# Attention block: the values' product in Strassen's form, and the softmax sums' reciprocals over a 128x4 table

### Which function is being tuned?

```python
h = _group_norm(x, gn_w, gn_b)                       # 32 groups
qkv = jnp.einsum('bchw,oc->bohw', h, qkv_w) + qkv_b[None, :, None, None]
q, k, v = jnp.split(qkv, 3, axis=1)
...                                                  # each reshaped to (b, n, c)
attn = jax.nn.softmax(jnp.einsum('bnc,bmc->bnm', q, k) * scale, axis=-1)
h = jnp.einsum('bnm,bmc->bnc', attn, v)
...
h = jnp.einsum('bchw,oc->bohw', h, proj_w) + proj_b[None, :, None, None]
return x + h
```

### What was edited?

V's values are made from seven block products of 256 columns for each of four row tiles (28 per batch), with partial sums that ScalarE copies from one PSUM bank to another and that VectorE adds. The constant operands pv grow from six to seven pairs of blocks. V's parts become ready in 12 pieces, eight of 256 and four of 512 columns, and the outputs' matmuls wait for them. The reciprocals are taken over a 128x4 table: SyncE moves one row of the sums to 128 partitions, VectorE inverts it, and SyncE takes it through DRAM back to 128 equal rows.

```diff
-    V_BANKS = [0, 3, 2, 1, 4, 7, 6, 5]
+    V_ORDER = [(0, P1), (1, P1), (0, P7), (0, P6), (1, P7), (1, P6), (0, P2), (1, P2), (0, P5), (1, P5),
+               (0, P4), (1, P4), (0, P3), (1, P3)]
+    V_PARTS = [("c11", 0), ("c11", 1), ("c12", 0), ("c12", 1), ("low", 0), ("low", 1),
+               ("c11", 2), ("c11", 3), ("c12", 2), ("c12", 3), ("low", 2), ("low", 3)]
...
-        pv_hi, pv_lo = sb("pv_hi", [P, 6, C], F32R), sb("pv_lo", [P, 6, C], F32R)
-        sb("pad", [P, 2, C])
+        pv_hi, pv_lo = sb("pv_hi", [P, 7, 2, HC], F32R), sb("pv_lo", [P, 7, 2, HC], F32R)
...
-        def product(bank, lhs, rhs, first, last, seeded=False):
+        def product(bank, lhs, rhs, first, last, seeded=False, cs=slice(0, CH)):
...
-            nc.tensor.matmul(ps[:, bank, :], lh, rh, start=first, stop=False, skip_group_check=seeded)
+            nc.tensor.matmul(ps[:, bank, cs], lh, rh, start=first, stop=False, skip_group_check=seeded)
...
-            def v_tile(m):
...
-                ms = slice(m % 4 * P, (m % 4 + 1) * P)
-                left, right = ((P1, P2), (0, 2)) if m < 4 else ((P5, P4), (0, 4))
-                for k in range(2):
-                    for t in range(2):
-                        mm = product(V_BANKS[m], (h_hi[:, left[k], t, ms], h_lo[:, left[k], t, ms]),
-                                     (pv_hi[:, right[k] + t, :], pv_lo[:, right[k] + t, :]),
-                                     k == 0 and t == 0, k == 1 and t == 1)
+            def v_product(r, i, p):
...
+                if p == P6:
+                    pe.wait_ge(v_seed, at(b, 8, 4 * r + i + 1))
+                if p == P5:
+                    pe.wait_ge(v_seed, at(b, 8, 4 * r + 2 + i + 1))
+                if p == P3:
+                    pe.wait_ge(v_add, at(b, 8, 4 * r + i + 1))
+                what = {P1: "a", P2: "a", P6: "u", P5: "u", P3: "u", P4: "y", P7: "e"}[p]
+                ms = slice(s * P, (s + 1) * P)
+                for t in range(2):
+                    mm = product(s_bank(i, what), (h_hi[:, p, t, ms], h_lo[:, p, t, ms]),
+                                 (pv_hi[:, p, t, :], pv_lo[:, p, t, :]), p in (P1, P7) and t == 0,
+                                 t == 1, seeded=True, cs=slice(0, HC))
                 mm.then_inc(v_mm, 1)
...
+            def v_seed_u(r, i):
...
+                nc.scalar.activation(ps[:, s_bank(i, "u"), 0:HC], ps[:, s_bank(i, "a"), 0:HC],
+                                     ACT.Copy).then_inc(v_seed, 1)
...
             def inverted(ch):
-                dve.wait_ge(sum_all, at(b, 2, ch + 1))
-                nc.vector.reciprocal(tot[:, ch, :], tot[:, ch, :]).then_inc(inverse, 1)
+                dve.wait_ge(spread, at(b, 32, 16 * (ch + 1)))
+                nc.vector.reciprocal(few[:, ch, :], few[:, ch, :]).then_inc(few_inv, 1)
...
+            def v_c22(r, i):
+                dve.wait_ge(v_mm, at(b, VN, V_MM[r, i, P5]))
+                dve.wait_ge(v_out7, at(b, 4, 2 * r + i + 1))
+                low = res[:, 2 * r + i, :]
+                nc.vector.tensor_tensor(low[:, HC:C], ps[:, s_bank(i, "u"), 0:HC], low[:, 0:HC],
+                                        ALU.add).then_inc(v_add, 1)
...
+        def sums_inverted(sp, b, ch):
+            sp.wait_ge(sum_all, at(b, 2, ch + 1))
+            sp.dma_start(few[:, ch, :], tot[0:1, ch, :].rearrange("o (p k) -> o p k", p=P)).then_inc(spread, 16)
+            sp.wait_ge(few_inv, at(b, 2, ch + 1))
+            sp.dma_start(sums_way[ch].rearrange("(p k) -> p k", p=P), few[:, ch, :]).then_inc(few_out, 16)
+            sp.wait_ge(few_out, at(b, 32, 16 * (ch + 1)))
+            sp.dma_start(tot[:, ch, :], sums_way[ch].partition_broadcast(P)).then_inc(inverse, 16)
```

More of the change, by code:

```diff
@@ L89, in group_norm_attention @@
     O_EV = {**{j: j + 1 for j in range(CT)}, **{CT + j: CT + k + 1 for k, j in enumerate(O_ORDER)}}
-    V_BANKS = [0, 3, 2, 1, 4, 7, 6, 5]
+    V_ORDER = [(0, P1), (1, P1), (0, P7), (0, P6), (1, P7), (1, P6), (0, P2), (1, P2), (0, P5), (1, P5),
+               (0, P4), (1, P4), (0, P3), (1, P3)]
+    VN = 2 * len(V_ORDER)
+    V_MM = {(r, *ip): r * len(V_ORDER) + k + 1 for r in range(2) for k, ip in enumerate(V_ORDER)}
+    V_PARTS = [("c11", 0), ("c11", 1), ("c12", 0), ("c12", 1), ("low", 0), ("low", 1),
+               ("c11", 2), ("c11", 3), ("c12", 2), ("c12", 3), ("low", 2), ("low", 3)]
+    VPN = len(V_PARTS)
+    V_AT = {p: i + 1 for i, p in enumerate(V_PARTS)}
     Q = NT // 2
@@ L149, in group_norm_attention @@
         ha, hm, hb = (sb(n, [P, CT]) for n in ("ha", "hm", "hb"))
+        few = sb("few", [P, 2, CH // P])
+        sums_way = [nc.dram_tensor(f"sums_way{ch}", [CH], F32, kind="Internal").ap() for ch in range(2)]
         wm_keep = [nc.dram_tensor(f"wm_keep{k}", [P, 7 * C], F32, kind="Internal").ap() for k in range(2)]
-        pv_keep = [nc.dram_tensor(f"pv_keep{k}", [P, 6 * C], F32, kind="Internal").ap() for k in range(2)]
+        pv_keep = [nc.dram_tensor(f"pv_keep{k}", [P, 7 * C], F32, kind="Internal").ap() for k in range(2)]
         x_in, small_in = sem("x_in"), sem("small_in")
@@ L173, in group_norm_attention @@
         p_hid, p_lod, summed, sum_all, inverse = (sem(n) for n in ("p_hid", "p_lod", "summed", "sum_all", "inverse"))
+        spread, few_inv, few_out = sem("spread"), sem("few_inv"), sem("few_out")
         v_mm, v_hid, v_lod = sem("v_mm"), sem("v_hid"), sem("v_lod")
+        v_seed, v_out7, v_add = sem("v_seed"), sem("v_out7"), sem("v_add")
         o_mm, o_ev = sem("o_mm"), sem("o_ev")
@@ L219, in s_bank, with v_part @@
             return 4 * i + "auye".index(what)
+        def v_part(part, s):
+            if part == "low":
+                return res[:, s, :], (4 + s, slice(0, C))
+            if part == "c11":
+                return ps[:, s_bank(s % 2, "a"), 0:HC], (s, slice(0, HC))
+            return ps[:, s_bank(s % 2, "u"), 0:HC], (s, slice(HC, C))
         def one_batch(view, b, js, ns):
@@ L316, in h_sums @@
             dve.wait_ge(h_full, at(b, CT, CT))
+            if not (isinstance(b, int) and b == 0):
+                dve.wait_ge(v_lod, at(b, VPN, 0))
             nc.vector.tensor_tensor(hsum, A21, A22, ALU.add).then_inc(h_sum, 1)
@@ L346, in h_rest @@
             h_lo_half(dve, b, P3)
-        def product(bank, lhs, rhs, first, last, seeded=False):
+        def product(bank, lhs, rhs, first, last, seeded=False, cs=slice(0, CH)):
             (lh, ll), (rh, rl) = lhs, rhs
-            nc.tensor.matmul(ps[:, bank, :], lh, rh, start=first, stop=False, skip_group_check=seeded)
-            nc.tensor.matmul(ps[:, bank, :], lh, rl, start=False, stop=False, skip_group_check=seeded)
-            return nc.tensor.matmul(ps[:, bank, :], ll, rh, start=False, stop=last, skip_group_check=seeded)
+            nc.tensor.matmul(ps[:, bank, cs], lh, rh, start=first, stop=False, skip_group_check=seeded)
+            nc.tensor.matmul(ps[:, bank, cs], lh, rl, start=False, stop=False, skip_group_check=seeded)
+            return nc.tensor.matmul(ps[:, bank, cs], ll, rh, start=False, stop=last, skip_group_check=seeded)
         WQ, WK, WV, WPT = range(4)
@@ L360, in group_norm_attention, with quarter @@
         POOL_TILES = 2
-        pk_hi = [ob[:, 0:2, :], res[:, 0:2, :], xs_b[:, 0, :].rearrange("p (t c) -> p t c", t=2)]
-        pk_lo = [res[:, 2:4, :], ob[:, 2:4, :], xs_b[:, 1, :].rearrange("p (t c) -> p t c", t=2)]
+        def quarter(row):
+            return row.rearrange("p (t c) -> p t c", t=2)
+        PV_ORDER = [P1, P2, P3, P5, P7, P6, P4]
+        pk_raw = [res[:, 2:4, :], ob[:, 2:4, :]]
+        PB11, PB12 = pk_raw[0][:, :, 0:HC], pk_raw[0][:, :, HC:C]
+        PB21, PB22 = pk_raw[1][:, :, 0:HC], pk_raw[1][:, :, HC:C]
+        pk_lo = {P1: PB11, P2: PB21, P3: PB22, P6: PB12, P5: quarter(xs_b[:, 1, 0:CH]),
+                 P7: quarter(xs_b[:, 1, CH:N]), P4: quarter(tot[:, 1, :])}
+        pk_hi = {P1: ob[:, 0:2, 0:HC], P6: ob[:, 0:2, HC:C], P2: res[:, 0:2, 0:HC], P3: res[:, 0:2, HC:C],
+                 P5: quarter(xs_b[:, 0, 0:CH]), P7: quarter(xs_b[:, 0, CH:N]), P4: quarter(tot[:, 0, :])}
+        PV_KEPT = 2 * len(PV_ORDER) * 16
         PV_FROM = [ps[:, 4:6, :], ps[:, 6:8, :]]
@@ L474, in act_setup @@
             for k in range(2):
-                nc.scalar.activation(pk_lo[k], PV_FROM[k], ACT.Copy).then_inc(pv_raw, 1)
+                nc.scalar.activation(pk_raw[k], PV_FROM[k], ACT.Copy).then_inc(pv_raw, 1)
             for p in H_ORDER[2:]:
@@ L567, in s_product @@
                 mm.then_inc(s_mm, 1)
-            def v_tile(m):
-                if m == 0:
+            def v_product(r, i, p):
+                s = 2 * r + i
+                if (r, i, p) == (0, 0, P1):
                     pe.wait_ge(pv_in, at(b, 32, 32))
[L572 to L584, removed]
-                ms = slice(m % 4 * P, (m % 4 + 1) * P)
-                left, right = ((P1, P2), (0, 2)) if m < 4 else ((P5, P4), (0, 4))
-                for k in range(2):
-                    for t in range(2):
```

(219 more changed lines are left out.)

### Where does the old version spend its time?

How to read it: one execution, slowest core, us unless ns; L and a number is a source line. 1 busy time by engine, 2 the same in 40 slices (tenths; PEclk the granted TensorE clock), 3 DMA queues, 4 the chain that set the end, 5 groups by cost and what they waited for, 6 DMA issues and landing times.

```text
span 2015.9 us, 25726 instructions
## 1 busy us (share of the span) xinstructions
PE 2003.2 (99%) x8864; PEld 1659.7 (82%) x8864; DVE 1631.0 (81%) x2062; ACT 930.3 (46%) x1262; POOL 345.5 (17%) x321
## 2 busy tenths in 40 slices
PE   8999999999999999999999999999999999999999
PEld 6888888888888888888888888888888888888887
DVE  7697887978779688796978879787797887969777
ACT  6454444545345454444543445444454534545441
POOL 2040210302103030120402104021030210303001
PEclk9999999999999999999999999999999999999999
DMA  5422325134051431424223242331513305142131
GB/s 198 167 95 93 133 78 183 78 125 151 25 187 73 160 121 39 169 94 166 94 83 125 94 166 94 109 138 54 187 73 138 143 21 187 73 182 99 62 127 42
DMA packets 59160, 233.12 MB, mean 116 GB/s; under 512 B 3328, under 2 KB 3328, under 8 KB 50944
## 3 DMA queue, kind: packets, MB, share of 16 engines
q1 hardware_dynamic: 59008, 232.80, 31.5%
q0 software_dynamic: 128, 0.01, 0.0%
HBM read 192.43 MB, written 40.37 MB: 115 GB/s over the span
## 4 chain that ended last, share of the span: by engine, by line
PE 99%; DMA 1%; DVE 0%; SPq 0%; issue 0%
PE ps L351 33%; PE ps L352 33%; PE ps L353 33%; DMA xs_b<-in_x 1%; PE ps L399 0%; DVE bn L238 0%; SPq L376 0%; PE ps L266 0%; PE ps L246 0%; DVE xs_b L930 0%; DVE ps L926 0%; DVE dmean L253 0%; SPq L416 0%; DVE dsq L257 0%; DVE dvar L259 0%
## 5 line engine op out<-in xcount | busy, mean ns | idle before, releaser
L351 PE MATMUL ps<-pt_hi,v_hi 128*128 128x512 f32 x1024 | 398.3, 389 | 0.0
L352 PE MATMUL ps<-pt_lo,v_hi 128*128 128x512 f32 x1024 | 398.3, 389 | 0.0
L353 PE MATMUL ps<-pt_hi,v_lo 128*128 128x512 f32 x1024 | 398.3, 389 | 0.0
L351 PE MATMUL ps<-g_hi,h_hi 128*128 128x512 f32 x896 | 348.5, 389 | 0.0
L352 PE MATMUL ps<-g_lo,h_hi 128*128 128x512 f32 x896 | 348.5, 389 | 0.0
L353 PE MATMUL ps<-g_hi,h_lo 128*128 128x512 f32 x896 | 348.5, 389 | 0.0
L1063 POOL PARTITION_ALL_REDUCE tot<-acc x32 | 70.3, 2197 | 1285.4 <-DVE acc L893 1285.4
L353 PEld LDWEIGHTS ps<-pt_hi,v_lo 128*128 128x128 f32 x1024 | 192.3, 188 | 39.9
L351 PEld LDWEIGHTS ps<-pt_hi,v_hi 128*128 128x128 f32 x1024 | 192.3, 188 | 39.8
L352 PEld LDWEIGHTS ps<-pt_lo,v_hi 128*128 128x128 f32 x1024 | 192.3, 188 | 39.8
L893 DVE TENSOR_TENSOR acc<-acc,st 128x512 f32<-128x512 f32 x192 | 138.9, 723 | 86.2 <-ACT st L696 74.1
(11 more groups left out here) (125 smaller groups left out, 3165.6 us busy)
## 6 DMA issues: line engine op xcount, KB each, us to landing
res<-in_x SPq DMA_DIRECT2D x31, 1024.0 KB, 5.5
wm_hi<-wm_keep SPq DMA_DIRECT2D x15, 1792.0 KB, 7.5
wm_lo<-wm_keep SPq DMA_DIRECT2D x15, 1792.0 KB, 11.4
pv_hi<-pv_keep SPq DMA_DIRECT2D x16, 1536.0 KB, 6.4
pv_lo<-pv_keep SPq DMA_DIRECT2D x16, 1536.0 KB, 9.7
xs_b<-in_x SPq DMA_DIRECT2D x17, 1024.0 KB, 5.0
xs_a<-in_x SPq DMA_DIRECT2D x16, 1024.0 KB, 4.8
ob<-in_x SPq DMA_DIRECT2D x15, 1024.0 KB, 7.0
```

What stands on the lines that cost most here:

```text
L351: nc.tensor.matmul(ps[:, bank, :], lh, rh, start=first, stop=False, skip_group_check=seeded)
L352: nc.tensor.matmul(ps[:, bank, :], lh, rl, start=False, stop=False, skip_group_check=seeded)
L353: return nc.tensor.matmul(ps[:, bank, :], ll, rh, start=False, stop=last, skip_group_check=seeded)
```

### What were the times without the change?

| what | value |
|---|---|
| time, median of 3 runs | 2020.57 us (2015.67 to 2021.84) |
| the profiled execution, its own time | 2017.67 us |
| its span | 2015.9 us |
| TensorE's mean granted clock | 0.997 |
| PE (matmul) busy | 2003.2 us, 8864 matmuls |
| PEld (weight load) busy | 1659.7 us, 8864 loads |
| VectorE busy | 1631.0 us (81%) |
| ScalarE busy | 930.3 us (46%) |
| GpSimd busy | 345.5 us (17%) |

### Faster or slower?

Change in run time: +1.7%.

The changed kernel took 2052.7 us (2048.29 to 2057.74, 4 runs) against 2020.57 us before: the ratio is 1.0167, with a 95% interval of 1.0144 to 1.019. It is slower by 32 us, where 24 us less were forecast, and the time lies outside the range of 1975 to 2030 us. The profiled execution has a span of 2046.6 us against 2015.9 us.

What follows compares the result with a forecast made beforehand. TensorE was taken to bound the kernel, with 99% of the chain of waits. V would save 1.6 us per batch, 25 us in sixteen, less 2 us for first-batch set-up: 1997 us, range 1975 to 2030.

Steps and rivals of the forecast that it cites:

- The price of a short matmul: In V, 256 columns cost 121 ns with loads overlapped; 168 take 20.3 us, 1.6 us less per batch; break-even 130 ns.
- The rival that the load of 0.19 us would set the pace: In V, short matmuls cannot hide their loads: V 31.9 us, kernel about 2180 us; slower in any form 0.18.
- the DMA round trip of the sums has the whole second output stage to hide in: In the second output stage, the transfers of the sums for the reciprocals stay hidden; no cost was put on them.
- VectorE is freed: On VectorE, two reciprocals of 3.3 us per batch go, so the new copies and sums fit beside TensorE.
- the first batch's longer operand set-up: In the first batch, making the longer constant operands was allowed 2 us.

### Why was the prediction wrong?

The measured outcome, 32 us slower, has one main cause: at each of the 15 batch boundaries TensorE, in G (the next batch's first stage), waits for a division whose reciprocals come back late through DRAM. The reciprocal of the second half's sums stood last in VectorE's fixed order, so its two transfers of 6.2 us began only when the next batch had started. Moving that one reciprocal ahead of eight operations of VectorE, with every transfer kept, brought the kernel from 2052.7 us to 1997.8 us, 1% faster than before the change (ratio 0.9899, 0.9877 to 0.992). That this is close to the forecast of 1997 us is partly luck: V gave slightly more than forecast, and the last batch cost 2.6 us that the forecast had not counted.

- **The price of a short matmul was right.** The forecast was 121 ns for a matmul of 256 columns, with its weight load hidden. The trace shows 120 ns throughout V, and V (the values' product) fell by 1.65 us per batch, 26.4 us in sum, where 25 us were forecast. The rival that the load of 0.19 us would set the pace did not occur.
- **The step that failed is the sentence that "the DMA round trip of the sums has the whole second output stage to hide in".** The sums of the second half were ready and their first transfer was issued about 15 us ahead of G. But the round trip has VectorE in its middle, where the reciprocal stands between the first transfer and the last two. VectorE takes its work in order, and the reciprocal waited behind the divisions of the first half and the low parts of the next input. The transfers after it had nothing left to hide in. The order was in the diff and in the kernel before; it was not read for this step.
- **That VectorE is freed was wrong where it counts.** The forecast took off two reciprocals of 3.3 us. What counts is when VectorE reaches the second one, and only the first lies ahead of it, so 3.2 us came off there. V's new sums add 3.3 us (52.8 us over 16 batches), its low parts in more pieces 0.7 us, and a tensor operation that had been short now meets a reduction on GpSimd and takes 2.0 us longer (see below). By these terms, an estimate that leaves out VectorE's own waits, it is 2.8 us later; the trace shows 2.8 us, counted from V's start (mean of the 15 boundaries). TensorE meanwhile arrives 1.65 us sooner. So the second reciprocal, which before began 4.3 us ahead of the next batch's first matmul, begins 0.1 us behind it.
- **Neither part does it alone.** V's form with the old wide reciprocals took 2009.4 us (0.9953, 0.9939 to 0.9966), and the table with plain V took 2017.7 us; the kernel before took 2017.9 us beside them. Cover at the boundary is four block products of G, 5.4 us, less one division of 0.7 us. Over the 15 boundaries the divisions started 0.2 to 0.4 us after the next batch before the change, 0.8 to 2.2 us with the table alone, 4.6 to 4.7 us with V's form alone and 6.4 to 7.6 us with both. V's form alone stood at the edge and G took 0.7 us more per batch; only both together overran it clearly.
- **The loss is larger than the wait.** Over 15 boundaries G grew by 57.2 us. The long gaps between matmuls hold 40.8 us of it; 15.8 us are matmuls that run at a slower pace after a gap, nearly all of them at the nine boundaries where the clock fell (next section but one). The forecast had no term for this.
- **Small terms:** the first batch's longer operand set-up cost S (the scores) 2.2 us, where 2 us were allowed, and the last batch's output stage 2.6 us, which had not been counted.

### What carries over to other kernels?

When work leaves a busy engine for a chain of transfers, ask at which place in that engine's order the short middle piece stands, and count the round trip from there, not from when the data is ready. Two parts of a change that each fit in the same slack have to be added up at the place where they meet: for each engine, how much later it arrives, and for the one that waits for it, how much sooner. A wait of two microseconds on TensorE should be priced with the slower matmuls that can follow it.

### What did the runs show of the hardware?

**The clock after a short wait.** The view by stretches of the changed kernel at a boundary between batches where G starts at 1289.00 (us, busy time and instructions of PE, PEld, DVE, ACT and POOL, then the granted clock as a share of 2.4 GHz, DMA share, GB/s):

```profile
1290.00:1294.00 4.00, 4.00 (x20) 3.30 (x19) 0.00 (x0) 1.18 (x2) 0.00 (x0) 1.00 0.12 39
1294.00:1296.40 2.40, 0.60 (x3) 0.18 (x1) 0.64 (x2) 0.00 (x0) 0.00 (x0) 1.00 0.74 171
1296.40:1298.20 1.80, 1.69 (x6) 1.38 (x7) 1.80 (x5) 0.00 (x0) 0.00 (x0) 0.86 1.00 388
1298.20:1300.80 2.60, 2.60 (x7) 1.99 (x6) 0.79 (x3) 1.83 (x4) 0.00 (x0) 0.50 0.05 18
```

TensorE had been busy without a break, then stood for about 2 us. The clock was still at its higher level when it resumed at 1296.51 and fell to the lower, 1.2 GHz, about 1.2 us later, with TensorE busy. There its matmuls start 0.43 us apart where they otherwise start 0.227 us apart:

```profile
1298.67 0.63 PE L374 MATMUL ps<-h_lo,wm_hi 128*128 128x512 f32 x1
1299.10 0.63 PE L375 MATMUL ps<-h_hi,wm_lo 128*128 128x512 f32 x1
```

It followed nine of the 15 such waits, and their length does not tell which: the clock fell after this one of 1.91 us and stayed at 1.00 after the longest, 2.70 us.

**A reduction on GpSimd stretches some of VectorE's work.** In the kernel after the change, first GpSimd and then VectorE:

```profile
1020.03 4.08 POOL L1223 PARTITION_ALL_REDUCE tot<-acc  x1 [5.90 <-DVE acc L1038]
```

```profile
1020.94 3.26 DVE L339 TENSOR_TENSOR res<-xs_a,xs_b 128x1024 f32<-128x1024 f32 x1
1024.23 1.22 DVE L341 TENSOR_TENSOR xs_a<-xs_a 128x1024 f32<-128x1024 f32 x1
```

The sum of two SBUF tiles takes 3.26 us while the reduction runs, and 1.21 us in the kernel with the wide reciprocals back, where the reduction met a reciprocal instead. The reduction itself shows 4.08 us here and 3.23 us there, as far as spans on GpSimd can be read. A reciprocal takes 3.34 us beside a reduction and 3.35 us without one. So the wide reciprocal had covered a reduction at no cost, and part of what its removal seemed to save was not there. The Trainium skill, "GPSIMD Engine Reference", section "1. Specifications", says that GpSimd shares its SBUF interfaces with VectorE and contends with its instructions that have two SBUF inputs. The trace agrees: the sum has two such inputs, the reciprocal one.

**A small transfer.** The 2 KB transfers of the sums land 2.0 us (few<-tot, the sums to the table) and 1.4 us (sums_way<-few, the table to DRAM) after issue, as medians of 32; the way back to 128 equal rows (tot<-sums_way, 256 KB) takes 4.1 us. The Trainium skill, "SBUF — State Buffer", section "The DMA setup-cost knee", puts a fixed cost of about 2 us on each transfer whatever its size; the first agrees and the second came in under it. No run tried to shorten the transfers; what helped was to issue the last two earlier.
